# Light outputs, gate and a sum of squares of an attention batch, each one unit later on VectorE

## The diff under test

On VectorE the light outputs of the batch before move from unit 0 to unit 1, its gate from unit 1 to unit 2, and the sum of squares of batch `i - 2` from unit 2 to unit 3 (in batch 2 it stays at unit 4). What stands in `besides` for a unit still comes last in it. Nothing changes on the other engines.

```diff
                 if i:
-                    if n == 0:
+                    if n == 1:
                         light_outputs(i - 1)
-                    if n == 1:
+                    if n == 2:
                         gate(i - 1)
                     if n == 6:
                         attended(i - 1)
...
                 if i >= 2:
-                    if n == (4 if i == 2 else 2) and i + 1 < B:
+                    if n == (4 if i == 2 else 3) and i + 1 < B:
                         variance(7 + i - 2, batch(i - 2))
```

## What the kernel has to compute

```python
x = x + 0.5 * ffn(layernorm(x))
x = x + attention(layernorm(x))
x = x + 0.5 * ffn(layernorm(x))

def ffn(x):                       # hidden size 512, weights [8, 128, 512]
    e = argmax(softmax(x @ router_w.T))
    return square(relu(x @ expert_fc[e])) @ expert_proj[e].T

def attention(x):                 # 16 heads of 8 channels, values are the keys
    q, k = split(x @ Wqk + bqk)
    # head h sees the last max(4, 128 // 2**h) tokens, itself included
    o = softmax(mask(q @ k.T / sqrt(8))) @ k
    g = softmax(x @ Wgate + bgate)            # one gate per head
    return (o * g[..., None]) @ Wproj + bproj
```

## Baseline

| | before |
|---|---|
| median of 3 runs | 558.52 us |
| the three runs | 554.27, 558.52, 564.5 us |
| the profiled execution | 564.03 us, its span 562.2 us |
| TensorE matmul busy | 418.2 us, 74% of the span |
| VectorE busy | 316.2 us, 56% |
| ScalarE busy | 284.4 us, 51% |
| GpSimd busy | 243.9 us, 43% |
| mean granted TensorE clock | 0.848 |
| chain that ended last, VectorE's share | 14% |

### Profiler output for the unedited kernel

One profiled execution on the slowest core, in us unless ns is written; L12 is line 12 of the kernel. 1 busy time (PEld: TensorE's weight loads), 2 busy tenths in 40 slices (PEclk: granted clock), 3 DMA queues, 4 the chain that ended last, 5 costly groups with the idle time before them and its releaser, 6 DMA issues.

```text
span 562.2 us, 10027 instructions
## 1 busy us (share of the span) xinstructions
PE 418.2 (74%) x2828; PEld 389.0 (69%) x2837; DVE 316.2 (56%) x674; ACT 284.4 (51%) x875; POOL 243.9 (43%) x246
## 2 busy tenths in 40 slices
PE   2744159982998638987899998886649962689991
PEld 2744159972998427786889788786548962689991
DVE  5855015521576325899788788979543750345550
ACT  3232026742665415857488688753415630466760
POOL 3065720043011671579084453544740547344552
PEclk9999659995999965979699799995655986699997
DMA  9952112221121550516063251230216112142210
GB/s 290 371 144 61 56 47 65 62 78 51 56 70 48 118 127 0 136 32 135 16 137 77 76 133 34 44 77 19 104 57 162 54 56 87 40 124 73 59 48 1
DMA packets 85357, 48.17 MB, mean 86 GB/s; under 512 B 45874, under 2 KB 80314, under 8 KB 85073
## 3 DMA queue, kind: packets, MB, share of 16 engines
q1 hardware_dynamic: 80272, 37.32, 25.6%
q0 software_dynamic: 5056, 10.52, 5.9%
HBM read 25.66 MB, written 22.98 MB: 87 GB/s over the span
## 4 chain that ended last, share of the span: by engine, by line
PE 49%; DVE 14%; another core or an unknown queue 12%; POOL 8%; issue 8%; ACT 5%; DMA 1%; ACTq 0%; POOLq 0%; DVEq 0%
PE bank L1268 14%; PE bank L1259 14%; POOL late L502 3%; PE bank L1378 3%; PE bank L1346 3%; PE bank L1234 2%; PE bank L1250 2%; POOL rows_d L483 2%; DVE osh L1018 2%; PE bank L1356 2%; ACT late L696 2%; PE bank L1327 2%; PE bank L1372 1%; DVE rows L809 1%
## 5 line engine op out<-in xcount | busy, mean ns | idle before, releaser
L1268 PE MATMUL bank<-wo,hT 128*128 x736 | 108.0, 293 | 49.5 <-ACT hT L618 49.4
L1268 PEld LDWEIGHTS bank<-wo,hT 128*128 128x128 f32 x736 | 96.3, 204 | 51.8 <-issue 51.5
L917 DVE TENSOR_SCALAR hT<-bank 128x512 f32<-128x512 f32 x92 | 63.6, 691 | 83.6 <-PE bank L1259 48.5
L1259 PE MATMUL bank<-xT,fcb 128*128 128x128 f32 x736 | 105.7, 290 | 6.0 <-ACT xT L602 6.0
L612 ACT ACTIVATE fcb<-fc 128x512 f32 x92 | 57.7, 629 | 101.8 <-PE bank L1259 51.4
L1259 PEld LDWEIGHTS bank<-xT,fcb 128*128 128x128 f32 x736 | 97.6, 207 | 7.1 <-ACT xT L602 7.1
L493 POOL DMA_INDIRECT out_rows<-late x46 | 45.2, 983 | 61.9 <-DVE late L926 42.1
L618 ACT ACTIVATE hT<-hT 128x512 f32<-128x512 f32 x92 | 57.6, 626 | 10.7 <-DVE hT L917 8.2
L706 ACT ACTIVATE PT<-bank 128x384 f32<-128x384 f32 (+1 forms) x56 | 28.8, 513 | 54.6 <-PE bank L1356 34.5
L502 POOL DMA_INDIRECT late<-y_d,slot x32 | 30.6, 955 | 54.7 <-DMA y_d<-ys 42.8
L979 DVE TENSOR_REDUCE nmax<-bank 128x1 f32<-128x256 f32 (+1 forms) x96 | 29.4, 348 | 42.4 <-PE bank L1346 28.5
(11 more groups left out here) (133 smaller groups left out, 800.5 us busy)
## 6 DMA issues: line engine op xcount, KB each, us to landing
ks<-k_d SPq DMA_DIRECT2D x32, 192.0 KB, 3.1
late_rows_d<-hT SPq DMA_DIRECT2D x5, 1028.0 KB
rows_d<-late SPq DMA_DIRECT2D x2, 1472.0 KB
xs<-rows_d SPq DMA_DIRECT2D x23, 128.0 KB
y_d<-ys SPq DMA_DIRECT2D x46, 64.0 KB
xs<-late_rows_d SPq DMA_DIRECT2D x23, 128.0 KB
late<-late_rows_d SPq DMA_DIRECT2D x2, 1225.5 KB, 6.4
fc<-in_w_fc SPq DMA_DIRECT2D x1, 2048.0 KB
```

The costliest lines, as they stand in the source:

```text
L917: nc.vector.tensor_scalar(hT[:, v, :, :].rearrange("p k c -> p (k c)"), bank[v][:, :], 0.0, None, ALU.max).then_inc(r_s, 1)
L1259: mm = pe.matmul(bank[v][:, k * 128:(k + 1) * 128], fcb[:, v, k * 128:(k + 1) * 128], xT[:, v, :], start=True, stop=True)
L1268: mm = pe.matmul(bank[OUT_BANK[f] + v][:, 0:128], hT[:, v, k, :], wo[:, ds(e, 1), k, :], start=(k == 0), stop=(k == KT - 1))
```

## On the chip

New time over old: 1.0177, so slower.

| | before | after |
|---|---|---|
| median of 10 runs | 562.79 us | 569.51 us |
| lowest and highest | 554.27 to 567.01 us | 565.38 to 574.59 us |
| ratio after / before, 95% interval | | 1.0177 (1.0111 to 1.0243) |
| the profiled execution | 564.03 us, span 562.2 us | 567.7 us, span 565.9 us |
| VectorE busy | 316.2 us | 310.8 us |

The change makes the kernel slower by 1.8%, about 10 us of 562.79 us by the ratio. The ratios in this document compare the means of each kernel's fast executions alone (here about 559 and 569 us), so they need not agree with the medians over all executions, which lie 6.7 us or 1.2% apart. Single executions of one kernel lie up to 13 us apart, so the two profiled spans (3.7 us apart) say little by themselves. The attention stretch has to be compared batch by batch.

The account below looks back on a forecast made before the run. VectorE and TensorE were taken to hold the attention stretch's chain of waits in turn. Terms 4 x 0.2 + 1.3 - 1 + 0.8 gave about +2 us, hence 560 us, range 552 to 567 us.

Parts of the forecast that it names:

- the sum of +2 us: Attention stretch: 4 x 0.2 us for batches 3 to 6, +1.3 for batch 2, -1 for batch 1, +0.8 for batch 7.
- The mechanism: Attention batches: extra maxima and waiting for scores put the gate, and with it TensorE's chain, up to 1.4 us later.
- The scores' wait: VectorE, maxima of unit 3: they come sooner but wait for scores ending at 308.55 us, up to 0.85 us new waiting.
- the maxima: VectorE ahead of the gate: one more pair of maxima, which stood behind the gate before, 0.53 us.
- The plain batches: Batches 3 to 6: later gate and less overlap with GpSimd nearly cancel, +0.2 us each.
- The relief: Gate's small steps on VectorE: a later gate leaves part of the overlap with GpSimd's products, saving up to 1.6 us.
- Batch 1: Batch 1 of the attention stretch: the change fills an idle of VectorE, -1 us.
- Batch 2: Sum of squares over 12 tiles precedes the gate, which GpSimd's 5.16 us bias add holds either way: +1.3 us.
- Batch 7: Slots of the tokens are computed ahead of the gate, though the maxima come sooner: +0.8 us.
- The sum of squares: The variance on VectorE: moving it is off the path, with no term of its own in the sum.
- The strongest other way: TensorE does probability turns during light outputs, never waits for the gate: 1.33 us saved in seven batches, about 549 us.

## Looking back

### Why the prediction was wrong

The measured outcome is +1.8% (ratio 1.0177, interval 1.0111 to 1.0243; the medians, 569.51 us beside 562.79 us, lie 1.2% apart). The prediction said 560 us, in a range of 552 to 567 us. The main cause: the change makes the gate end later on VectorE, and TensorE's first dense outputs of the next batch may not overwrite their bank before the gate has read it. TensorE's waits for the gate grew from 11.2 to 19.5 us. What shows it: when VectorE copied the 128x128 outputs out early and TensorE waited for the copy, the changed order took 548.09 us and the earlier order 553.17 us, and the seven batches from the first light exponential to the last took 162.1 and 162.3 us. With the wait gone, the later gate costs nothing.

The step that failed is the sum of +2 us. In the profiles the stretch from the light heads' exponential to the gate's last write grew by 8.7 us over seven batches (forecast about 2), and the work behind the gate by 3.7 us (forecast 0); the end took about 4 us back (forecast 0), some 8 us together. The periods of single profiles move by a few us with the clock, so the split is less sure than the total. The base was off too: the forecast started from 558.52 us, the median of three executions, and that of ten is 562.79 us. Of the 9.5 us between 560 and 569.51 us, 4.3 us are this.

- **The mechanism was right.** The prediction named the gate's last write as what holds TensorE, and more maxima plus a wait for scores ahead of it as the cost. The scores' wait was forecast at up to 0.85 us and measured at 0.87 us in each of batches 2 to 6, but at 2.57 us in batch 1; the maxima were forecast at 0.53 us and measured at 0.54 us.
- **The plain batches** were forecast at +0.2 us each, as small steps of the gate would take less time once they no longer ran beside GpSimd's products. For batches 3 to 6 the stretch up to the gate grew by 1.3, 0.3, 0.8 and -0.2 us, 2.2 us in all beside 0.8. The relief is real (in batch 4 the gate's first addition, L1030, took 0.25 us instead of 1.02 us), but other steps are caught beside GpSimd instead: in batch 4 the multiplication at L1038 took 1.32 us instead of 0.56 us, and in batch 3 the last addition of the light outputs, L1020, 1.00 us instead of 0.26 us. The Trainium skill, Advanced Engine Details and Errata, section GPSIMD Details, says that GpSimd shares a read and a write interface with VectorE, and that instructions with two SBUF inputs conflict. The traces agree: L1030, with two such inputs, took 0.17 to 4.66 us, and the reduction at L1018, with one, 1.74 or 1.75 us every time.
- **Batch 1 failed in sign.** The prediction took -1 us for a filled idle of VectorE. The idle was not filled but grew: 2.57 us for scores instead of 1.19 us for GpSimd. The residual add for 12 tiles stood at the end of unit 1, behind the gate; now it is ahead of it, and took 2.49 us. The prediction does not name this piece. The gate came 2.1 us later.
- **Batch 2**, where the sum of squares over 12 tiles came ahead of the gate, was forecast at +1.3 us and measured at +1.4 us.
- **Batch 7 was mis-sized.** Forecast +0.8 us up to the gate, measured +3.0 us, 1.6 us of it the slots of the tokens, which now come ahead of the gate. Part comes back behind the gate (8.5 to 6.5 us) and at the end.
- **The clock was left out of the sum.** Behind the gate the batches took 3.7 us more in all: batches 3 to 5 about 6.6 us more, where TensorE ran at 1.2 GHz for more of the stretch, and batches 2 and 7 less. The same 72 matmuls of batch 5 took 8.46 us at a granted clock of 1.00 and 11.73 us at 0.72, behind an idle of 1.15 and 1.94 us at the gate. It is no accident of one profile: the work behind the gate took 73.4 and 74.4 us in the two kernels in which TensorE waits for a gate at its old place, the kernel before and the one that moves the sum of squares alone, and 77.4 to 80.3 us in the four in which TensorE waits for a later gate. The Trainium skill, TensorE: Matmul & The Clock Gate, section HAM oscillation, warns that idle gaps between bursts bring the slow clock back. The traces agree in direction, but the length of the gap does not set it alone: idles of 1.33 us (batch 4 before) and 1.32 us (batch 6 after) were followed by a clock of 0.72 and of 0.84.
- **The end gives back** some 4 us (29.3 us from the last light exponential to the second expert layer instead of 33.0 us), because the slots of the tokens now come before the gate. In the three kernels with this order it took 27.9 to 29.3 us, in the five without it 33.0 to 38.2 us. The prediction did not have this either.
- **The sum of squares** was called off the path. Moved alone, it left the kernel at 560.22 us beside 560.86 us.

The strongest other way of the prediction said 549 us, if TensorE never waited for the gate. That did not come with the change, as nothing in it removes the wait. With the copy added, the changed order took 548.09 us.

### What to carry to other kernels

Before a piece of work is moved back in an in-order queue, look for who waits for its last write, and list everything that now stands ahead of it, the special cases of single batches too. If another engine waits only because it may not overwrite a buffer, a short copy (0.28 us here) frees that buffer; the order of the rest then matters little (with the copy, seven batches took 162.3 us in the earlier order and 162.1 us in the later one). The Trainium skill, PSUM — Partial Sum Buffer, section PSUM bank collisions raise a hardware error, says that two engines may not be in one bank and quadrant at once even at different columns, so the copy goes to SBUF and not to free columns of the same bank; no run here shows such a collision.

### What the runs showed of the hardware

In the last batch TensorE, ScalarE and VectorE stand almost still together, twice, while GpSimd scatters rows by indirect DMA; from 406 to 408 us TensorE and ScalarE work a little between. Windows of the kernel before (columns as above):

```profile
402.00:404.00 2.00, 0.00 (x0) 0.00 (x0) 0.23 (x2) 0.00 (x0) 1.70 (x2) 1.00 0.37 132
404.00:406.00 2.00, 0.00 (x0) 0.00 (x0) 0.00 (x0) 0.24 (x1) 1.39 (x3) 0.82 0.23 82
...
408.00:410.00 2.00, 0.00 (x0) 0.00 (x0) 0.00 (x0) 0.00 (x0) 1.50 (x2) 0.50 0.34 119
410.00:412.00 2.00, 0.00 (x0) 0.00 (x0) 0.00 (x0) 0.00 (x0) 0.42 (x1) 0.50 0.22 78
```

The timeline of the same kernel names no engine as the releaser:

```profile
412.92 0.38 ACT L596 ACTIVATE rT<-bank 128x256 f32<-128x256 f32 x1 [5.50 <-remote]
412.93 0.69 DVE L1051 TENSOR_TENSOR rows<-bank,rows 128x512 f32<-128x512 f32 x1 [10.67 <-remote]
```

The scatter's instructions end at 410.4 us, and the engines go on at 412.9 us. In the kernel after they end at 422.9 us, and VectorE goes on at 425.3 us. The kernel after has 8.80 us of its chain there under "another core or an unknown queue". The Trainium skill, Runtime: NRT & Kernel Launch, section Instruction fetch mechanics, says that each engine fetches its instructions in blocks through a DMA queue of its own; a fetch that queues behind the scatter's packets would look like this. That is argued, not shown: no run here takes the scatter away, and the profile of the kernel before records no packet of its instruction queues between 398 and 414 us, which speaks against it as far as these records are complete.
